# First cross-attention by whole batches: one score event and one mixing event a batch, keys two batches ahead

### Which function is being tuned?

```python
qkv = (x @ qkv_w.T).reshape(B, N, 3, H, D).transpose(2, 0, 3, 1, 4)      # x after a layer norm, 16 heads of 8
q, kx, vx = (qkv[0], qkv[1], qkv[2])
q = rmsnorm(q, q_norm_w)
kx = rmsnorm(kx, k_norm_w)
kv = (context @ kv_y_w.T).reshape(B, M, 2, H, D).transpose(2, 0, 3, 1, 4)
ky, vy = (kv[0], kv[1])
ky = rmsnorm(ky, k_norm_w)
k = jnp.concatenate([kx, ky], axis=2)
v = jnp.concatenate([vx, vy], axis=2)
attn = jax.nn.softmax(jnp.einsum('bhnd,bhmd->bhnm', q, k) * scale, axis=-1)
out = jnp.einsum('bhnm,bhmd->bhnd', attn, v).transpose(0, 2, 1, 3).reshape(B, N, C)
return out @ proj_w.T + proj_b
```

### What does the change do?

Scores of a batch become one event of four row groups and fill all four PSUM banks; mixing of a batch becomes one event of four column groups. The context's keys are made two batches ahead, the values one batch ahead, with a buffer of values for each of the four batches. TensorE's order for a tile becomes a loop over batches, with the tile's own work put at fixed places in it; an item that borrows a PSUM bank (`spare`, `x_free`, `y_free`) makes the next user of that bank wait. The copies of the values and of the own keys' turned probabilities go from ScalarE to VectorE. The squaring and the normalisation of the own queries and keys, the spreading of the softmax's denominators, the sum over heads and the join of the two parts go to GpSimd.

The core of the diff:

```diff
-            def scores(t, s, u):
-                b, p = divmod(u, 2)
+            def scores(t, s, b):
 ...
-                if S["exped"].given(t, u - 1):
-                    pe.wait_ge(S["exped"].sem, S["exped"].upto(t, u - 1))
+                if S["exped"].given(t, 2 * b):
+                    pe.wait_ge(S["exped"].sem, S["exped"].upto(t, 2 * b))
 ...
-                for g in range(2):
-                    gg = 2 * p + g
+                for g in range(G):
+                    mine = slice(g * GW, (g + 1) * GW)
+                    mm = pe.matmul(ps_s[:, g, 0:KEYS], wide[mine, s, b, :, :], kT[mine, b % 2, :], ...)
-            def mix(t, s, u):
+            def mix(t, s, b):
-                pe.wait_ge(S["pT"].sem, S["pT"].upto(t, u + 1))
+                pe.wait_ge(S["pT"].sem, S["pT"].upto(t, 2 * b + 2))
 ...
+                    for g in range(G):
+                        mine = slice(g * GW, (g + 1) * GW)
+                        mm = pe.matmul(ps_o[mine, b, :], v[:, b, c, mine], pT[:, g // 2, g % 2, c, :], ...)
+            def x_free(t, b):
+                if S["k"].given(t, b + 1):
+                    pe.wait_ge(S["k"].sem, S["k"].upto(t, b + 1))
+            def y_free(t, b):
+                pe.wait_ge(S["v"].sem, S["v"].upto(t, b + 1))
 ...
             # TensorE, one tile
+                for b in range(BT):
+                    one, two = ahead(t, s, b, 1, nxt), ahead(t, s, b, 2, nxt)
+                    spare_x = (("xT", t + 1), ("qk_kept", t + 1), ("qk_log", t + 1), ("vl", t + 1))[b] if nxt else None
+                    spare_y = None
+                    scores(t, s, b)
+                    if b:
+                        turn(t, s, 2 * b - 1)
+                    elif prev:
+                        turn(t - 1, n, UN - 1)
+                    if one:
+                        values(*one)
+                    if nxt:
+                        x_free(one[0], one[2])
+                        if b == 0:
+                            turn_x(t + 1)
+                        elif b == 1:
+                            own_qk(t + 1)
+                        elif b == 2:
+                            own_sums(t + 1)
+                        else:
+                            own_values(t + 1, n)
+                    if b:
+                        mix(t, s, b - 1)
+                    elif prev:
+                        turn_own(t - 1, n)
+                    if two:
+                        keys(*two, spare=spare_x)
+                    if b == 0 and before:
+                        y_free(one[0], one[2])
+                        project(t - 2)
+                        spare_y = ("with_bias", t - 2)
+                    if b == 0 and prev:
+                        mix(t - 1, n, BT - 1)
+                        mix_own(t - 1, n)
+                    if b == 2 and prev:
+                        y_free(one[0], one[2])
+                        gather(t - 1)
+                        spare_y = ("o_parts", t - 1)
+                    turn(t, s, 2 * b)
+                    if two:
+                        key_sums(*two, spare=spare_y)
 ...
             # ScalarE, one tile
+                for b in range(BT):
+                    one, two = ahead(t, s, b, 1, nxt), ahead(t, s, b, 2, nxt)
+                    if one:
+                        log(*one)
+                    if b == 0 and nxt:
+                        norm_x(t + 1)
+                    if one:
+                        root(*one)
+                    exp(t, s, 2 * b)
+                    if b == 0 and nxt:
+                        keep_xT(t + 1)
+                    if b == 2 and nxt:
+                        own_logs(t + 1)
+                    exp(t, s, 2 * b + 1)
+                    if two:
+                        square(*two)
+                    if b == 2 and nxt:
+                        own_root(t + 1)
 ...
             # VectorE, one tile
+                for b in range(BT):
+                    one = ahead(t, s, b, 1, nxt)
+                    if b == 0 and prev:
+                        invert(t - 1, n)
+                    if b == 0 and nxt:
+                        norm_x(t + 1)
+                    maximum(t, s, 2 * b)
+                    if one:
+                        norm_k(*one)
+                    if b:
+                        keep_pT(t, s, 2 * b - 1)
+                    elif prev:
+                        keep_pT(t - 1, n, UN - 1)
+                    maximum(t, s, 2 * b + 1)
+                    if one:
+                        keep_values(*one)
+                    if b == 0 and prev:
+                        keep_own(t - 1)
+                    if b == 0 and before:
+                        with_bias(t - 2)
+                    if b == 1 and nxt:
+                        keep_qk(t + 1)
+                    if b == 1 and prev:
+                        keep_own_head(t - 1)
+                    if b == 2 and prev:
+                        combine(t - 1, n)
+                    if b == 3 and nxt:
+                        own_values(t + 1, n)
+                    keep_pT(t, s, 2 * b)
+                    if b == 3 and more:
+                        moments(t + 2)
```

More of the change, by code:

```diff
@@ L810, in col, with tile_of @@
         return cols[:, COLS.index(k):COLS.index(k) + 1]
+    def tile_of(what, t):
+        return what[:, t, :] if isinstance(t, int) else what[:, bass.ds(t, 1), :]
     S = signals(nc, "x", f"k_made:{BT} k_squared:{BT} kss:{BT} k_log:{BT} k_root:{BT} k:{BT} v_made:{BT} v:{BT} "
[L813 to L816, removed]
+                f"kx_in:{BT} scored:{BT} maxed:{UN} exped:{UN} kept:{UN} turned:{UN} pT:{UN} mixed:{BT} "
+                "stats mean log rstd normed xT_turned xT qk_made qk_squared qk_kept qkss qk_log qk_root qkn own_q "
+                "q_wide own_made vx vl px_turned pxT mixed_all inv maskinv last_scaled spread spread_last masked halved "
+                "summed o_made o_parts oT projected with_bias done")
     ctx_in = [Signal(nc.alloc_semaphore(name=f"x_ctx_in{s}"), 16) for s in range(2)]
@@ L846, in run @@
             start()
-            tile(0, 0, prev=False)
-            tile(1, 1)
+            tile(0, 0, prev=False, before=False)
+            tile(1, 1, before=False)
             with eng.Fori(1, TILES // 2 - 1) as i:
@@ L851, in run, with ahead @@
                 tile(i * 2 + 1, 1)
-            tile(TILES - 2, 0)
-            tile(TILES - 1, 1, nxt=False)
+            tile(TILES - 2, 0, more=False)
+            tile(TILES - 1, 1, nxt=False, more=False)
             finish()
+        def ahead(t, s, b, n, nxt):
+            if b + n < BT:
+                return t, s, b + n
+            return (t + 1, 1 - s, b + n - BT) if nxt else None
         @block.sync
@@ L913, in mix @@
                 for c in range(MC):
-                    for g in range(2):
-                        at = (2 * p + g) * GW
-                        mm = pe.matmul(ps_o[at:at + GW, b, :], v[:, b % 2, c, at:at + GW], pT[:, u % 2, g, c, :],
+                    for g in range(G):
+                        mine = slice(g * GW, (g + 1) * GW)
+                        mm = pe.matmul(ps_o[mine, b, :], v[:, b, c, mine], pT[:, g // 2, g % 2, c, :],
                                        start=(b == 0 and c == 0), stop=False, skip_group_check=True)
@@ L934, in mix_own, with keys, key_sums, values @@
                 mm.then_inc(S["mixed_all"].sem, 1)
-            def keys(t, s, j):
-                if j == 0:
+            def keys(t, s, b, spare=None):
+                if b == 0:
                     ctx_wait(pe, t, s)
-                pe.matmul(ps_x[:, 0:M], w("c_k"), ctxT[:, s, j, :], start=True, stop=True)\
-                    .then_inc(S["k_made"].sem, 1)
[L942 to L949, removed]
+                if spare:
+                    pe.wait_ge(S[spare[0]].sem, S[spare[0]].upto(spare[1]))
+                if S["k"].given(t, b):
+                    pe.wait_ge(S["k"].sem, S["k"].upto(t, b))
+                pe.matmul(ps_x[:, 0:M], w("c_k"), ctxT[:, s, b, :], start=True, stop=True)\
+                    .then_inc(S["k_made"].sem, 1)
+            def key_sums(t, s, b, spare=None):
+                pe.wait_ge(S["k_squared"].sem, S["k_squared"].upto(t, b + 1))
+                if spare:
+                    pe.wait_ge(S[spare[0]].sem, S[spare[0]].upto(spare[1]))
+                if S["v"].given(t, b):
+                    pe.wait_ge(S["v"].sem, S["v"].upto(t, b))
+                pe.matmul(ps_y[:, 0:M], same8, kraw2[:, b % 2, :], start=True, stop=True).then_inc(S["kss"].sem, 1)
+            def values(t, s, b):
+                pe.wait_ge(S["k_log"].sem, S["k_log"].upto(t, b + 1))
                 for c in range(MC):
-                    mm = pe.matmul(ps_y[:, c * D:(c + 1) * D], ctxT[:, s, j, c * P:(c + 1) * P], w("c_v"),
+                    mm = pe.matmul(ps_y[:, c * D:(c + 1) * D], ctxT[:, s, b, c * P:(c + 1) * P], w("c_v"),
                                    start=True, stop=True)
                 mm.then_inc(S["v_made"].sem, 1)
```

(219 more changed lines are left out.)

208 lines of the change are left out of this document (68 added, 140 removed).

### What did one profiled run look like?

One profiled execution on the slowest core, in us unless ns is written; L12 is line 12 of the kernel. 1 busy time (PEld: TensorE's weight loads), 2 busy tenths in 40 slices (PEclk: granted clock), 3 DMA queues, 4 the chain that ended last, 5 costly groups with the idle time before them and its releaser, 6 DMA issues. The chain is left out here.

```text
span 3551.5 us, 84986 instructions
## 1 busy us (share of the span) xinstructions
PE 2862.8 (81%) x28352; PEld 2271.5 (64%) x28352; DVE 2216.1 (62%) x6112; ACT 1615.1 (45%) x4701; POOL 1392.7 (39%) x2320
## 2 busy tenths in 40 slices
PE   7999999999666614995999999999996776664990
PEld 4666666666555504995778777777785665553670
DVE  4766776776577742664776677766765555665342
ACT  4666666666444401332444444444444555563440
POOL 1222222222177751004777777777752220212006
PEclk9999999999877756997999999999997997886995
DMA  2000000000011144663111111111100000002212
GB/s 85 19 23 18 18 18 20 21 18 13 5 48 48 50 169 118 175 173 88 36 34 31 32 35 34 34 29 34 34 17 1 1 0 5 16 15 90 69 52 72
DMA packets 158458, 159.70 MB, mean 45 GB/s; under 512 B 23457, under 2 KB 137377, under 8 KB 157473
## 3 DMA queue, kind: packets, MB, share of 16 engines
q1 hardware_dynamic: 83872, 89.23, 8.3%
q0 software_dynamic: 20480, 41.98, 4.0%
q10 hardware_dynamic: 53888, 25.70, 2.5%
HBM read 103.35 MB, written 53.48 MB: 44 GB/s over the span
## 5 line engine op out<-in xcount | busy, mean ns | idle before, releaser
L1780 ACT ACTIVATE y_prob<-y_ps_s,y_mx 128x514 f32<-128x514 f32 x256 | 176.3, 689 | 450.5 <-DVE y_mx L1988 450.5
L1913 POOL DMA_INDIRECT y_picked<-f_ys,idy x256 | 246.3, 962 | 328.3 <-POOLq L98 286.0
L2288 POOL DMA_INDIRECT f_xs<-acc,f_idx x256 | 260.2, 1017 | 151.7 <-issue 77.7
L83 POOL TENSOR_TENSOR x_px<-x_prob,consts 128x64 f32<-128x64 f32 x256 | 75.6, 295 | 560.4 <-ACT x_prob L1114 560.4
L1594 PEld LDWEIGHTS y_ps_o<-y_v,y_pT 128*128 128x128 f32 x2048 | 248.8, 191 | 59.5 <-issue 42.0
L1594 PE MATMUL y_ps_o<-y_v,y_pT 128*128 128x64 f32 x2048 | 272.1, 276 | 10.9 <-DVE y_om L2081 9.6
L1114 ACT ACTIVATE x_prob<-x_ps_s,x_mx 128x289 f32<-128x289 f32 x512 | 250.4, 495 | 45.9 <-DVE x_mx L1275 42.3
L1282 DVE COPY x_pT<-x_ps_t 128x512 f32<-128x512 f32 x256 | 176.9, 691 | 146.3 <-PE x_ps_t L902 142.2
L1988 DVE TENSOR_REDUCE y_mx<-y_ps_s 128x1 f32<-128x514 f32 x256 | 175.8, 687 | 64.4 <-PE y_ps_s L1566 62.5
L1788 ACT ACTIVATE y_pT<-y_ps_t 128x512 f32<-128x512 f32 x256 | 152.7, 596 | 139.1 <-PE y_ps_t L1580 138.9
L888 PE MATMUL x_ps_s<-x_kT,x_wide 32*128 32x289 f32 x1024 | 195.3, 458 | 3.2 <-issue 3.2
(11 more groups left out here) (489 smaller groups left out, 8420.5 us busy)
## 6 DMA issues: line engine op xcount, KB each, us to landing
fe_xg<-f_xs SPq DMA_DIRECT2D x320, 64.0 KB, 2.1
f_ys<-fe_yk ACTq DMA_DIRECT2D x160, 128.0 KB, 2.3
x_ctxT<-ctx_dram SPq DMA_DIRECT2D x32, 514.0 KB, 3.5
y_ctxT<-ctx_dram SPq DMA_DIRECT2D x32, 514.0 KB, 3.5
f_weights<-w_one_dram SPq DMA_DIRECT2D x1, 10240.0 KB, 29.3
ge_xg<-g_xs SPq DMA_DIRECT2D x72, 64.0 KB, 1.8
g_ys<-ge_yk ACTq DMA_DIRECT2D x72, 64.0 KB, 1.5
f_xs<-acc,f_idx POOLq DMA_INDIRECT x256
```

Source lines behind the costliest of these rows:

```text
L1780: ins = act.activation(prob[:, p, :, :], ps_s[:, 2 * p:2 * p + 2, 0:M], ACT.Exp, bias=mx[:, p:p + 1], accum_out=den[:, s, b, p:p + 1])
L1913: pool.indirect_dma_start(out=picked[:, t % 2, k * D:(k + 1) * D], out_offset=None, in_=ys, in_offset=bass.IndirectOffsetOnAxis(ap=idy[:, ...
L2288: pool.indirect_dma_start(out=self.xs, out_offset=bass.IndirectOffsetOnAxis(ap=self.idx[:, t, k:k + 1], axis=0), in_=self.normed[:, t, :], ...
```

### How long did it take before?

| what | value |
|---|---|
| time, median of 3 runs | 3556.49 us (3551.56 to 3561.77) |
| profiled execution: its own time, its span | 3551.56 us, 3551.5 us |
| first cross-attention | about 0 to 905 us of the span |
| TensorE busy, whole span | 2862.8 us (81%) |
| VectorE busy, whole span | 2216.1 us (62%) |
| ScalarE busy, whole span | 1615.1 us (45%) |
| GpSimd busy, whole span | 1392.7 us (39%) |

### What did the forecast say?

Scores waiting for the previous batch's last exponential, then key squaring, were to bind: four batches sum to roughly 27.9 us a tile against 27.3, so 20 us over 32 tiles, plus a little for the clock: 3578 us, range 3500 to 3660.

### What happened to the run time?

Run time stayed within half a per cent, up by 0.43%.

| | before | changed |
|---|---|---|
| time, median of 5 runs each | 3556.49 us (3551.56 to 3561.77) | 3571.27 us (3566.15 to 3576.11) |
| ratio to before | | 1.0043, 95% interval 1.0031 to 1.0056 |
| profiled execution: time, span | 3551.56, 3551.5 us | 3576.11, 3574.2 us |
| last addition of the stage ends, by the timeline | 906.6 us | 926.3 us |
| length of a tile, mean of the last 31 | 27.17 us | 27.76 us |

The kernel became slower, by about 15 us. The profiled execution of the kernel before is its fastest of five and that of the changed kernel its slowest, so the traces differ by more than the medians, by 22.7 us of span. Of these the stage takes 19.7 us, and the rest of the kernel 3 us, which is within what single runs differ by (3551.56 to 3561.77 us before). So the whole effect lies in the first cross-attention.

A forecast was written before the change was run, and what follows sets the result against it.

The forecast's parts named there:

- The saving in TensorE's queue: First cross-attention, TensorE: 2.4 us on scores and 2.2 us on mixing, 4.6 us a tile, 145 us in all, if unopposed.
- Four row groups: Score event on TensorE: four row groups at once should take about 0.75 us, little over the pair's 0.76.
- the 2.2 that the sum has: Mixing events on TensorE: removing four of eight, each 0.63 us, was forecast to save 2.2 us a tile.
- something else would come to bind: First cross-attention: the 4.6 us a tile saving would not hold, since scores lose their second half of PSUM.
- scores wait for the last exponential of the batch before: Scores in PSUM: all four groups wait for the previous batch's last exponential, a chain of 4.6 us a batch.
- the squaring of keys and its sum: Between the exponentials and the next scores: squaring keys two batches ahead and its sum, about 1 us; 5.6 us at best.
- The batches: Four batches of a tile: about 7.6 us first, 7.2 third, 6.3 to 6.8 the others, roughly 27.9 us together.
- keys would wait behind VectorE's work: Key making in three batches: keys also wait behind more VectorE work, giving about 6.3 to 6.8 us a batch.
- the own-key mixing: First batch of a tile: the own-key mixing waits for its copy, giving about 7.6 us.
- the gather: Third batch of a tile: the 1.9 us gather waits for the values' copy, giving about 7.2 us.
- The tile before: First cross-attention before the change: a tile of four batches takes about 27.3 us, 32 times.
- a little more: TensorE's clock, 0.99 before: if it falls as TensorE idles, a little is added to the 20 us; no size given.

### Why was the prediction right, and where it was not?

Forecast were 3578 us and a slowdown; 3571.27 us were measured, 1.0043 of before.

The main cause: merging the events took 3.9 us of work off TensorE in each tile of 27 us, and the new order handed it all back as waits: TensorE's idle time rose from 0.7 to 5.2 us a tile. In the changed order TensorE stops in three of a tile's four batches for a result that stands late in VectorE's list, 0.9, 1.9 and 1.0 us, and VectorE then stops for the scores that TensorE has behind that stop. The longest of these waits, 1.90 us a tile in front of the mixing event, was for the masked copy of the previous tile's mixed heads. With that one copy alone put ahead in VectorE's order, the kernel took 3526.01 us, 0.9912 of before: faster than before by 0.9% where the change had made it slower by 0.4%. The smaller part of the slowdown is TensorE's clock, which fell to 1.2 GHz for some 3.5 us in ten tiles, where it did so in four before.

Point by point:

- The saving in TensorE's queue was put at 4.6 us a tile; its busy time fell by 3.9 us (26.5 to 22.6). Four row groups were estimated at 0.75 us, about the time of two, and took 0.77 us against 0.76. Right in the main. (Four mixing events of 0.63 us are 2.5 us and not the 2.2 that the sum has; the forecast does not rest on it, since it was added up from batches.)
- That something else would come to bind and use this up: right, and the reason for the forecast's side.
- What would bind: the forecast said that scores wait for the last exponential of the batch before, since they now fill all of PSUM's score banks, and that the squaring of keys and its sum, 1 us, come between. This step failed. The last exponential ended 1.75 to 2.8 us before the next scores, in every batch. With the masked copy alone moved, the last exponential of the second batch ended 4.39 us behind its scores (4.36 without the move), and still the next scores came after 5.81 us and not 7.04. It was TensorE's own order, with its waits for VectorE, that held the scores back.
- The batches were forecast at about 7.6 us for the first, 7.2 for the third and 6.3 to 6.8 for the others, 27.9 in all; without half clock they took 7.1, 7.0, 7.1 and 6.1 to 6.3, 27.5 in all. That keys would wait behind VectorE's work was right in kind: the first batch waited 0.9 us so, the fourth 1.0. The second batch's wait for the masked copy was not seen (it is an old dependence, one `wait_ge` in the first mixing event of a tile), and the first and fourth batches were put too high. In the first the own-key mixing, and in the third the gather, were to wait for copies; neither waits in the trace. The errors cancelled in part. The tile before, put at 27.3 us, was 27.17, which also brought the forecast nearer.
- The clock was given "a little more" without a number. With idle matmuls filling two of TensorE's waits the clock stayed at 2.4 GHz and the kernel took 1.0017 of before, so half clock cost the changed kernel about 9 us (4 to 15). The kernel before loses 6 us to it by its own trace, so of the 15 us some 12 are order, 0.37 us a tile (27.5 against 27.13 without half clock), and the rest is clock (by the traces 6 of 18). The tile of 27.76 us that was measured is 27.5 of order and 0.26 of clock, where the forecast had 27.9 of order. The total came out close partly by luck.

Where the values' copy belongs: the Trainium skill, in "TensorEngine Tiling (Array Packing)", section PSUM Bottleneck, says that after TensorE is sped up by tiling, the copies out of PSUM may become the bottleneck, and that ScalarE and VectorE should share them. The traces agree. With the values' copy moved back to ScalarE, which the change had relieved of it, a tile without half clock fell from 27.5 to 26.5 us, and together with the masked copy's move the kernel took 3495.21 us, 0.9823 of before. But VectorE was busy only 227 of 360 us in mid-stage, and the masked copy's move, which took no work off it, won more than the values' copy's move alone (without half clock 1.25 us a tile against 0.98). So the place of a copy in VectorE's list cost at least as much as the length of the list.

Not settled: how much each remaining wait is worth beyond these two moves; what would shorten the third batch, which took 7.12 us without half clock in every run; what each part of the change (merged events, keys two batches ahead, work moved to VectorE and to GpSimd) is worth, since they were not run apart; and why the half-clock stretches come in some tiles and not in others that hold the same wait.

### What carries over to other kernels?

When an engine's work is made shorter, look first at what each of its events waits for in the new order: an engine that works its list in order can lose a saving whole when late copies on another engine stand in front of it, as TensorE did here. Two engines that each show waits for the other, with neither near 100% busy (here TensorE 81%, VectorE 63%), may form a ring. Test it by moving the awaited item ahead in its engine's list, or work ahead of it to an engine that is less loaded; here both moves shortened the tile. And when a change makes TensorE idle where it was dense, read the granted clock of the tiles one by one, since a gain in the order can be eaten by it, as some 12 were of the 31 us that the values' copy, moved alone, won in the order.

### What did the hardware show?

Row groups ran side by side without a price that shows: a score event of four groups took 0.77 us, one of two 0.76. Half-clock stretches of some 3.5 us, each worth 1.1 to 1.6 us, came in ten tiles of the changed kernel, and in nearly every second tile with the values' copy alone moved; they vanished from the stage's steady tiles both when the 1.9 us wait was taken away and when it and the fourth batch's 1.0 us wait were filled with idle matmuls. In the kernel before, with TensorE busy 97% of the time, four came all the same. VectorE's normalisation of the next tile's rows, an instruction on SBUF alone, took 477 ns after 338, while those that read PSUM kept their length (753 and 753 ns); in mid-stage of the changed kernel a multiplication of GpSimd, for the softmax's denominators, ran beside it for some 0.3 us, where before a shorter one of GpSimd overlapped it by 0.14. That the one is the cause of the other was not tested.
